# Flamingo block, 32 rows of attention on one core: inverse softmax sums, the turning of x and VectorE's work placed in other steps

## The edit

The inverse sums of a group are spread over 32 columns each by ScalarE (`spread_inverses`, ahead of the exponentials of steps 2, 6, 10, 14) where VectorE did it. The copy of the turned inverse sums (`copy_rcp`) stands at the end of steps 3, 7, 11, 15, the step in which TensorE turns them, where it was at the start of the step behind. x is turned in steps 4 and 6, behind the V projection, where it was in steps 6 and 8 ahead of the projection; its rounding is in steps 6 and 9 (was 7 and 9) and its split in 7 and 10 (was 7 and 9). On VectorE the sine product of k, the padding, the mask, the statistics and the variance change steps.

```diff
--- before.py
+++ after.py
@@ -160,6 +160,7 @@
         x_rounded = sem("x_rounded")
         x_split = sem("x_split")
         pad_ready = sem("pad_ready")
+        mask_ready = sem("mask_ready")
 
         projected = {n: sem(f"{n}_projected") for n in "qkvo"}
         rope_read = {n: sem(f"{n}_rope_read") for n in "qk"}
@@ -436,6 +437,17 @@
                     act.wait_ge(projected["v"], b.count(TT, t + 1))
                     nc.scalar.activation(v_sb[:, b.c, t, :], bank_of("v", b, t)[:, :], ACT.Copy).then_inc(v_copied, 1)
 
+            def spread_inverses(b, g):
+
+                if not b.exists:
+                    return
+
+                act.wait_ge(pv_done, b.count(HG, g - 1))
+                act.wait_ge(rcp_done, b.count(HG, g + 1))
+                nc.scalar.activation(rcp_wide[:, g % 2, :, :].rearrange("p t (h d) -> p (t h) d", d=DH),
+                                     row_rcp[:, :, :].rearrange("p t h -> p (t h)").unsqueeze(2).to_broadcast([P, TT * HG, DH]),
+                                     ACT.Copy).then_inc(rcp_spread, 1)
+
             def copy_rcp(b, g):
                 if not b.exists:
                     return
@@ -458,13 +470,15 @@
             def body(b):
                 for s in range(H):
                     copy_probt(*b.head(s - 2))
-                    if s % HG == 0:
-                        copy_rcp(*b.group(s // HG - 2))
+                    if s % HG == 2:
+                        spread_inverses(*b.group(s // HG - 1))
                     exponentials(b, s)
+                    if s % HG == 3:
+                        copy_rcp(*b.group(s // HG - 1))
                     if s in (6, 8):
                         copy_v(b + 1, (s - 6) // 2)
-                    if s in (7, 9):
-                        round_x(b + 2, (s - 7) // 2)
+                    if s in (6, 9):
+                        round_x(b + 2, (s - 6) // 3)
                     if s in (1, 5):
                         round_out(b + -1, 2 + s // 4)
                     if s in (12, 14):
@@ -543,17 +557,19 @@
                     dve.wait_ge(mask_loaded, b.count(16, 16))
                     nc.vector.tensor_scalar(pad[:, :], mask_int[:, :], 0.0, -BIG, ALU.is_equal, ALU.mult).then_inc(pad_ready, 1)
 
-            def build_mask(b):
+            def build_mask(b, t):
                 if b.exists:
                     dve.wait_ge(pad_ready, b.count(1, 1))
-                    for lo, hi in ((0, P), (P, 3 * P)):
-                        nc.vector.scalar_tensor_tensor(mask_sb[:, b.c, lo:hi], pad[:, 0:hi - lo], 1.0,
-                                                       causal_sb[:, lo:hi], ALU.mult, ALU.add)
+                    lo, hi = ((0, P), (P, 3 * P))[t]
+                    nc.vector.scalar_tensor_tensor(mask_sb[:, b.c, lo:hi], pad[:, 0:hi - lo], 1.0,
+                                                   causal_sb[:, lo:hi], ALU.mult, ALU.add).then_inc(mask_ready, 1)
 
             def mask_scores(b, h):
 
                 if not b.exists:
                     return
+                if h == 0:
+                    dve.wait_ge(mask_ready, b.count(TT, TT))
 
                 dve.wait_ge(prob_transposed, b.count(H, h - 3))
                 dve.wait_ge(scored, b.count(H, h + 1))
@@ -575,18 +591,10 @@
             def invert_sums(b, g):
                 if not b.exists:
                     return
+
+                dve.wait_ge(rcp_spread, b.count(HG, g))
                 dve.wait_ge(exp_done, b.count(H, HG * g + HG))
                 nc.vector.reciprocal(row_rcp[:, :, :], row_sum[:, g % 2, :, :]).then_inc(rcp_done, 1)
-
-            def spread_inverses(b, g):
-
-                if not b.exists:
-                    return
-
-                dve.wait_ge(pv_done, b.count(HG, g - 1))
-                dve.wait_ge(rcp_done, b.count(HG, g + 1))
-                nc.vector.tensor_copy(rcp_wide[:, g % 2, :, :].rearrange("p t (h d) -> p t h d", d=DH),
-                                      row_rcp[:, :, :].unsqueeze(3).to_broadcast([P, TT, HG, DH])).then_inc(rcp_spread, 1)
 
             def scale_out(b, g):
                 if not b.exists:
@@ -613,31 +621,27 @@
                         scale_out(*b.group(s // HG - 2))
                     if s % HG == 1:
                         invert_sums(*b.group(s // HG - 1))
-                    if s % HG == 2:
-                        spread_inverses(*b.group(s // HG - 1))
                     if s == 0:
                         rope_cos("k", b + 1, 1)
-                    if s == 1:
                         rope_sine("k", b + 1, 1)
                     if s == 3:
                         rope_cos("q", b + 1, 0)
                         rope_sine("q", b + 1, 0)
+                    if s == 4:
+                        padding(b + 1)
                     if s == 5:
                         rope_cos("q", b + 1, 1)
                         rope_sine("q", b + 1, 1)
-                    if s == 7:
-                        padding(b + 1)
-                    if s in (7, 9):
-                        split_x(b + 2, (s - 7) // 2)
+                    if s in (7, 10):
+                        split_x(b + 2, (s - 7) // 3)
+                    if s in (7, 14):
+                        build_mask(b + 1, s // 14)
                     if s == 8 and not (b + 2).is_first:
                         round_ctx(b + 2)
-                    if s == 11:
-                        build_mask(b + 1)
                     if s in (11, 12):
                         add_residual(b + -1, s - 11)
-                    if s in (12, 13):
-                        statistics(b + 3, s - 12)
-                    if s == 14:
+                        statistics(b + 3, s - 11)
+                    if s == 13:
                         variance(b + 3)
                     if s == 15:
                         rope_cos("k", b + 2, 0)
@@ -791,12 +795,12 @@
                     transpose_probs(*b.head(s - 2))
                     if s % HG == HG - 1:
                         products(*b.group(s // HG - 1))
-                    if s in (6, 8):
-                        transpose_x(b + 2, (s - 6) // 2)
                     if s < 4:
                         project_across("q", b + 1, s // 2, s % 2)
                     elif s < 8:
                         project_along("v", b + 1, s // 2 - 2, s % 2)
+                        if s % 2 == 0:
+                            transpose_x(b + 2, s // 2 - 2)
                     elif s < 12:
                         project_along("o", b + -1, s // 2 - 4, s % 2)
                     else:
```

## The computation

```python
x = x + tanh(g_xattn) * attention(layernorm(x), ctx, ctx, mask, Wq, Wk, Wv, Wo, bo)
x = x + tanh(g_ffn) * ffn(layernorm(x), w_gate, w_up, w_down)
# x, ctx: (32, 256, 512) float32; 16 heads of 32; RoPE on q and k; padding and causal mask
# attention: softmax(rope(q) @ rope(k).T / sqrt(32)) @ v, then @ Wo.T + bo
# ffn: (silu(x @ wg.T) * (x @ wu.T)) @ wd.T, hidden 1536, weights are int / 127
```

## Baseline

| | before |
|---|---|
| median of three runs | 2455.62 us |
| the profiled execution: time, span | 2453.59 us, 2451.8 us |
| mean granted TensorE clock | 0.987 of full |
| busy over the span: PE, DVE, ACT, POOL | 96%, 60%, 47%, 35% |
| busy from 600 to 1200 us (attention): PE, DVE, ACT, POOL | 589.8, 410.2, 394.1, 407.9 us |
| heads scored from 300 to 1200 us | 380, so 2.37 us a head and 37.9 us a row |
| TensorE, start of one score to the next, across a step with half of a wo projection and no wait | 727.85 to 729.78: 1.93 us |
| the same, step with products and no wait (707.28 is a row's step 0) | 713.12 to 716.21: 3.09 us |
| the same, step with the turning of half of x | 720.05 to 722.40: 2.35 us |

### Profiler output for the unedited kernel

How to read it: one execution, slowest core, us unless ns; L and a number is a source line. 1 busy time by engine, 2 the same in 40 slices (tenths; PEclk the granted TensorE clock), 3 DMA queues, 4 the chain that set the end, 5 groups by cost and what they waited for, 6 DMA issues and landing times. The chain is left out here.

```text
span 2451.8 us, 51158 instructions
## 1 busy us (share of the span) xinstructions
PE 2350.9 (96%) x17786; PEld 2106.0 (86%) x17786; DVE 1475.2 (60%) x4769; ACT 1140.4 (47%) x3691; POOL 854.8 (35%) x838
## 2 busy tenths in 40 slices
PE   4999999999999999999968999999999999999999
PEld 4888888888888888888847899999999999999998
DVE  4676766676767666667638455555555555555554
ACT  2666666666666666666646222222222222222222
POOL 5666767667676676676510000000000000000000
PEclk9999999999999999999978999999999999999999
DMA  5876777767777777677734100110001010000000
GB/s 156 138 157 131 148 152 140 144 140 139 151 139 143 149 141 151 132 146 150 113 72 162 36 18 35 35 35 18 35 35 36 18 35 36 35 18 35 36 35 18
DMA packets 97410, 223.51 MB, mean 91 GB/s; under 512 B 16512, under 2 KB 21120, under 8 KB 96640
## 3 DMA queue, kind: packets, MB, share of 16 engines
q1 hardware_dynamic: 97152, 220.20, 41.4%
HBM read 85.92 MB, written 33.55 MB: 49 GB/s over the span
## 5 line engine op out<-in xcount | busy, mean ns | idle before, releaser
L1138 PE MATMUL gu_ps<-ffn_xt_hi,ffn_hi 128*128 128x256 f32 x3072 | 500.3, 285 | 8.2 <-issue 4.8
L407 ACT ACTIVATE prob<-prob,neg_max 128x128 f32<-128x128 f32 (+1 forms) x1024 | 455.8, 449 | 109.6 <-DVE neg_max L562 105.4
L954 ACT ACTIVATE th<-gu_ps 128x256 f32<-128x256 f32 x384 | 148.0, 385 | 765.9 <-PE gu_ps L1138 765.9
L1138 PE MATMUL gu_ps<-ffn_xt_lo,ffn_hi 128*128 128x256 f32 x3072 | 493.1, 283 | 0.0
L1138 PEld LDWEIGHTS gu_ps<-ffn_xt_hi,ffn_hi 128*128 128x128 f32 x3072 | 444.4, 191 | 38.9 <-issue 9.2
L1048 DVE SCALAR_TENSOR_TENSOR silu<-th,gu_ps 128x256 f32<-128x256 f32 x384 | 161.8, 421 | 492.9 <-ACT th L954 492.9
L1138 PEld LDWEIGHTS gu_ps<-ffn_xt_lo,ffn_hi 128*128 128x128 f32 x3072 | 423.8, 191 | 0.0
L934 POOL TENSOR_TENSOR ffn_rstd<-ffn_var_eps,ffn_minus_half 128x2 f32<-128x2 f32 x32 | 22.7, 709 | 1093.9 <-DVE ffn_var_eps L1030 1093.9
L422 ACT ACTIVATE probt<-probt_ps 128x384 f32<-128x384 f32 x384 | 188.9, 492 | 313.7 <-PE probt_ps L763 309.4
L562 DVE CUSTOM_DVE_ANT_0 prob<-score_ps,mask_sb 128x128 f32<-128x128 f32 (+1 forms) x1024 | 319.9, 350 | 2.6 <-PE score_ps L748 2.4
L1150 PE MATMUL down_ps<-ffn_hi,hid_lo 128*128 128x512 f32 x768 | 304.7, 397 | 0.0
(11 more groups left out here) (103 smaller groups left out, 5131.5 us busy)
## 6 DMA issues: line engine op xcount, KB each, us to landing
k_stack<-kt_hi SPq DMA_DIRECT2D x256, 128.0 KB, 4.7
q_stack<-qt_hi SPq DMA_DIRECT2D x256, 128.0 KB, 4.9
ctx_raw<-in_ctx_t SPq DMA_DIRECT2D x32, 512.0 KB, 5.3
x_raw<-in_x SPq DMA_DIRECT2D x32, 512.0 KB, 4.7
k_stack<-kt_lo SPq DMA_DIRECT2D x128, 128.0 KB, 4.6
q_stack<-qt_lo SPq DMA_DIRECT2D x128, 128.0 KB, 5.4
x_res<-in_x SPq DMA_DIRECT2D x32, 512.0 KB, 6.2
x_scratch<-x_res SPq DMA_DIRECT2D x32, 512.0 KB, 2.9
```

What stands on the lines that cost most here:

```text
L407: last = nc.scalar.activation(prob[:, h % 4, lo:hi], prob[:, h % 4, lo:hi], ACT.Exp, bias=neg_max[:, h % 4, t:t + 1], scale=-1.0, accum_ou ...
L954: nc.scalar.activation(th[:, k % 2, :], gu_ps[k % 3][:, 0:S], ACT.Tanh, scale=0.5 * DEQ).then_inc(tanh_done, 1)
L1138: last = nc.tensor.matmul(gu_ps[k % 3][:, w * S:(w + 1) * S], weights[:, k, w, i * P:(i + 1) * P], xt[:, b.c, i, :], start=(n == 0), stop= ...
```

## On the chip

Run time went down by 1.4%.

The change makes the kernel faster: 2421.14 us (median of 4 runs, 2417.93 to 2422.85) against 2454.89 us for the kernel before beside it, ratio 0.9862 with a 95% interval of 0.9843 to 0.9881. The profiled execution has a span of 2418.9 us against 2451.8 us.

A forecast was written before the change was run, and what follows sets the result against it. TensorE in attention was taken to wait only for the mask, with VectorE held: 31 rows x 1.35 = 42 us at most, about 0.85 of it, 35 us, less some for other waits, 28 us, giving 2427 us, range 2408 to 2448.

The forecast's parts named there:

- Two holds: VectorE ahead of the next mask: 152.9 us for ScalarE's copy of inverse sums, 86.6 us for rounded x; both taken away.
- The other moves: Remaining moves of VectorE's work: claimed only to level its list; no size given.
- 35 us as all there was to win: TensorE's mask waits in attention: 31 full rows times 1.35 us, 42 us at most, of which about 35 us counts.
- the discount of 0.85: TensorE's weight loads for scores: the matmul before partly covers each wait, leaving about 0.85 of it.
- the 36.4 us that the undisturbed steps add up to: Attention row without waits, against 37.9 us a row; mask waits of 1.35 us claimed as most of the gap.
- the one on the bank of V: Second half of x needs V's bank: copy ends 722.17, TensorE comes about 722.7, so 0.4 us of spread is just in time.
- 7 us for all waits that come up elsewhere: Unplaced new waits: some taken off the 35 us, leaving an expected gain of 28 us.
- ScalarE has room for the spread: The spread moves 0.45 us a group from VectorE to ScalarE, claimed to have room for it.
- the forecast's slower case: At V's bank: with 0.8 us spread and late exponentials, TensorE waits 1.5 us a row; gain gone, 2460 us.

## Afterwards

### Why the prediction was right

The forecast was 2427 us with a range of 2408 to 2448 us, and the kernel took 2421.14 us against 2454.89 us. The measured cause of the gain is that VectorE is no longer held by late x ahead of the masks that TensorE waits for. With x alone turned, rounded and split sooner the kernel took 2432.21 us against 2451.73 us; with everything new but x it took 2454.95 us against 2453.32 us, no gain at all. The rest of the gain is the early copy of the turned inverse sums, which counts only once x is early. That the number came so close is in part luck: the forecast took too little for what there was to win and too little for what the change costs.

- **What bounds the kernel.** The forecast said that TensorE in attention waits almost only for the mask, because VectorE works its list in order and is held in it, and is not overloaded. The traces agree: from 300 to 1200 us TensorE's weight loads waited 32.4 us for the mask before and 0.3 us after, and the four steps of a row in which these waits fell (8 to 11, the half of x that left them set aside) take 1.33 us less. The Trainium skill, "PSUM — Partial Sum Buffer", section "Engine vs sequencer instructions", states that the queues of VectorE, ScalarE and GpSimd are strictly first in, first out; the traces agree, since the mask behind a split of x that idled 1.42 us came late, and was in time when it stood ahead of the split.
- **Two holds.** It named the late copy of the turned inverse sums (152.9 us of VectorE's idle time) and the late rounding of x (86.6 us), and treated them as two alike. They are not. By the longer idle time the copy should weigh more, but moved without x it brought nothing: the masks of steps 12 to 15 came sooner (0.15 us a row), but in step 7 the copy stood ahead of the rounding of x in ScalarE's list and put it off by 0.27 us, which made steps 8 to 11 0.26 us longer, and the mask waits were 40.2 us. Once x is early, the copy is worth 14.6 us (2435.74 us with the copy late, 2421.14 us with it early). That, too, is late masks: with the copy late, VectorE idles for it 2 us and more, and the mask behind its other work ends just after TensorE could go on, which makes step 13 0.17 us and step 1 0.10 us longer in nearly every row.
- **The other moves.** It said that they only level VectorE's list. With them put back, and x and the copy early, the kernel took 2421.81 us, so there they are worth nothing.
- **The size of the gain.** The forecast took 35 us as all there was to win, from 1.35 us of listed weight-load waits a row of which 0.85 counts. With the second half of x turned one step later still, where it waits for no bank, the kernel took 2406.74 us against 2451.73 us, 45 us less, at 36.40 us a row against 37.84 before. So the discount of 0.85 was not borne out, and the 0.17 us of step 13 was not in the list of waits. The forecast had the better measure beside it, 37.9 us a row against the 36.4 us that the undisturbed steps add up to, and did not use it for its sum.
- **The price.** The step that failed is the one on the bank of V. The forecast saw that the second half of x goes to the bank that ScalarE must first empty of V, and judged that it is emptied just in time, since TensorE would come to it at about 722.7 us in the row it read, and the copy of V ended at 722.17 us. But TensorE's next weight load stood at 722.18 us there with half of x ahead of V's products, and without it TensorE comes about 0.4 us sooner. In the changed kernel the weight loads idle 0.67 us for the bank, and step 6 takes 2.93 us where a step with half of x took 2.35 us. Turning that half one step later took 14.4 us off (2421.14 to 2406.74 us, 0.47 us a row), where the forecast allowed 7 us for all waits that come up elsewhere. It also said that ScalarE has room for the spread. In all it has, but not in step 6, where the spread stands ahead of the copy of V: with the spread back on VectorE the kernel took 2412.49 us, 8.7 us less, and from 300 to 1200 us 8.2 of the 15.4 us for which the weight loads waited on the bank were left. So a part of the change works against it, and the forecast's slower case, in which TensorE waits for this bank, had the mechanism, at 1.5 us a row where it costs about 0.5.

What stays open is how much the other moves and the spread on ScalarE help when the copy is late. With the copy late and x early, step 9 took 2.43 us in the mean with the spread and the other work of VectorE where they were, and 2.06 us with both changed; they were not changed one by one there.

### What to carry to other kernels

When one engine's list is in order, look at what stands directly ahead of the instruction that the bottleneck waits for, and at what that in turn waits for; the largest idle total of a helper engine is not the most valuable one, since moving it can hand the same hold to the next item. The pace of a stage (start to start of a repeated row or step, against the same with no wait) measured what was to be won better than the sum of the listed waits: a wait of a tenth of a us can be missing from the list, and counts in every row. And a helper's mean load says nothing of one step: ask what the added work stands ahead of in that step.

### What the runs showed of the hardware

The cast of ctx on VectorE (128x1024, always the same) took from 0.69 to 2.92 us after. Its length depends on what GpSimd does at the time, above all on its add to the residual, also 128x1024. Timelines after, GpSimd and then VectorE:

```profile
1003.32 1.29 POOL L348 TENSOR_TENSOR qt_lo<-rope_sum,qt_hi 128x512 fp32r<-128x512 f32 x1
1004.57 2.85 POOL L356 TENSOR_TENSOR x_res<-x_res,gate_bo 128x1024 f32<-128x1024 f32 x1
...
1040.81 2.40 POOL L356 TENSOR_TENSOR x_res<-x_res,gate_bo 128x1024 f32<-128x1024 f32 x1
```

```profile
1004.25 0.91 DVE L552 CAST ctx_hi<-ctx_raw 128x1024 fp32r<-128x1024 f32 x1 [0.34 <-PE proj_ps L722]
...
1041.09 2.68 DVE L552 CAST ctx_hi<-ctx_raw 128x1024 fp32r<-128x1024 f32 x1 [0.33 <-PE proj_ps L722]
```

When GpSimd's add starts first, the cast ends 0.56 us behind it (1043.77 against 1043.21): it waits and then runs, and its length in the profile holds the wait. At 1004.25 us the cast starts within another operation of GpSimd's that ends at 1004.61 us, and ends 0.55 us behind that one (1005.16), after 0.91 us; now the add that comes next waits for the cast and takes 2.85 in place of 2.40 us. With the copy late and x early the cast mostly came behind the end of the add, took 0.68 us in most rows and 0.87 us in the mean; after the change it is 2.01 us in the mean, so part of the time that VectorE won is spent there. The Trainium skill, "SBUF — State Buffer", section "SBUF: two separate sides", describes a pair of ports shared by VectorE and GpSimd, held for a whole instruction, while the other is blocked; these rows agree.
